# Moving softmax-denominator steps between iterations of an attention kernel's software pipeline

## The chip, the cores and the metric

The kernel runs on one core of one Trainium2 chip. The metric is the device time of one execution in microseconds. Before the change it is 2176.21 us, the median of 3 runs from 2170.61 to 2176.61. Five engines work on their own queues and wait for each other by semaphores. Here three of them matter: PE (TensorE, matmuls and transposes), ACT (ScalarE, exponentials and copies) and DVE (VectorE, products, reductions and copies). Each executes its instructions strictly in the order in which the program writes them.

## The reference, cut to what matters

Two residual layers: causal multi-head attention with an extra "null" key and value and a bias for relative positions, then a mixture of experts. The change is in the attention.

```python
# x: 4 batches x 1024 tokens x 512; 16 heads of 64
xn = ln(x, g_norm)
q  = l2norm(heads(xn @ Wq)) * q_scale
k, v = split(xn @ Wkv)            # one key/value head for all 16
k, v = l2norm(k) * k_scale, v     # the null key and value are put in front of them
sim  = q @ k.T * 8 + attn_bias    # bias by head and distance, causal mask
attn = softmax(sim)
x    = x + ln(heads_joined(attn @ v) @ Wout, g_out)
x    = x + moe(x)                 # from about 1430 us on
```

The softmax is computed unnormalized: weights exp(score) times exp(bias); their products with the values and their sums (denominators) are gathered side by side, and each head's output is multiplied by the reciprocal of its denominator at the end.

## The kernel before, in words

Each of the 4 batches is worked in 4 windows, d = 0 to 3. A window holds two pairs of heads (n0 and n0 + 1), 10 iterations `it`, two fills F in each; a pair has 10 fills, numbered f = 0 to 9, so that F = 10 n + f. A fill is a stretch of up to 512 queries against 128 keys for both heads of a pair. A fill goes through: scores on PE (L852, into one of two score banks), exp on ACT (L575, into one of four E buffers), weighing by the bias on DVE (L1247), and, one iteration later, values (L880, 64-column matmuls into bank 0 of psV) and sums (L892, 32-column matmuls into bank 1 of psV) on PE. In each iteration PE runs the scores of two fills and then the values and sums of the two fills before them.

A half-head m (a pair's queries 0 to 511 at fills 0 to 2, 512 to 1023 at fills 3 to 9) begins with the null key's part: L872 puts the null value's part into bank 0, the two matmuls L875 the null key's part of the denominators into bank 1. At its end come: `ev` (DVE, L1255: the values copied out of bank 0), `den` (ACT, L581: the denominators copied out of bank 1), `r0` (ACT, L586 and L587: a first reciprocal by log and exp), `rr` (DVE, L1259 and L1261: one Newton step), `rx0` and `rx1` (ACT, L597: each four copies that spread one half of the reciprocals), `norm` (DVE, L1269: the product). The next half-head of a bank may only start once `ev` and `den` are done.

Beside the fills, windows d < 3 prepare the next window's queries: `Qa`, `Qb` (PE, L915, the projection), `sq`, `red`, `y`, `qn` (norms, on ACT and DVE: L608, L1275 and L1276, L613 and L614, L47 to L1283), `TQo` and `TQe` (PE, L934, transposes for the odd and the even pair of heads), `hi_o` and `hi_e` (ACT, L622) and `lo_o` and `lo_e` (DVE, L1290), which copy these out as high and low parts. `pz`, `nexp`, `pn` (L1297, L626, L1305) make the null key's weights, `NT` (PE, L944) transposes them at the next window's start, and `eh` (ACT, L633 and L634) and `el` (DVE, L1311) copy these. In window d = 3 of the first three batches the next batch's tokens are normalized and transposed instead (`T`, L961; `xh`, L647; `xl`, L1339) and its keys and values projected (`kv`, L971; `kvc`, L1345). The last batch's d = 3 has only steps that prepare the experts' weights.

Where these steps stand is not worked out by a scheduler: tables name, for an engine, the iteration and one of three places ("pre", "mid" and "end") at which a step is written: before the iteration's first fill, between its two, and after the second. PE_Q (d < 3) and PE_X (d = 3) are PE's, ACT_D and ACT_L and DVE_D and DVE_L hold the denominator steps of ACT and DVE, ACT_Q and DVE_Q the query steps. The number beside a denominator step is the half-head counted from the window's first: 0 to 3 for its own, -1 for the previous window's last, -2 for the one before that. Where one place has steps from several tables, `together` puts them in the order of its arguments (the query table first for d < 3).

After a batch's last window comes its epilogue: the last denominator steps (half-head 15 of the batch), the key transposes' copy for the next batch (`kTc`), the output product `Y` (PE, L1015) of operands made by `aoh` (ACT, L671) and `aol` (DVE, L1382), layer norm and router logits; there `kn` is DVE's chain for the next batch's keys (L47 to L1365).

Of the kernel before, what the change touches and what calls it, by code (L numbers as in the profile page):

```python
# [187 lines left out]
def fill_width(f):  # L188
# [6 lines left out]
PE_Q = {(1, "pre"): (("TQo", 0), ("Qa", 0)), (2, "mid"): (("TQo", 1), ("Qb", 0)), (3, "end"): (("Qa", 1),),  # L195
        (4, "end"): (("Qb", 1),), (5, "end"): (("Qa", 2),), (6, "pre"): (("Qb", 2),), (7, "mid"): (("Qa", 3),),
        (8, "end"): (("TQe", 0), ("Qb", 3)), (9, "end"): (("TQe", 1),)}
PE_X = {(1, "pre"): (("T", 0), ("TQo", 0)), (2, "mid"): (("TQo", 1),), (3, "pre"): (("T", 1),), (3, "end"): (("T", 2),),
        (4, "pre"): (("T", 3),), (4, "end"): (("kv", 0),), (5, "end"): (("T", 4),), (6, "pre"): (("T", 5), ("T", 6)),
        (6, "end"): (("T", 7),), (7, "mid"): (("kv", 1),), (8, "pre"): (("kv", 2),), (8, "end"): (("Qa", 0),), (9, "end"): (("Qb", 0),)}  # L200
# [62 lines left out]
def attention(nc, a, sb, dr, sem, psum, out):  # L263

    e = {n: sem(n) for n in EVENTS}
# [92 lines left out]
    with block_ctx as block:  # L358
# [150 lines left out]
        def _(act):  # L509
# [177 lines left out]
            def windows(b, more):  # L687
                for d in range(4):
# [7 lines left out]
                    table = together(head, ACT_Q, ACT_D) if d < 3 else together(head, ACT_D, ACT_L)  # L696
# [65 lines left out]
            for b in range(B):  # L762
# [9 lines left out]
                r0(16 * b + 15)  # L772
                if more:
                    for i in range(4):
                        kTc(b + 1, i)
                for i in range(NT):
# [4 lines left out]
                    if i < 2:  # L781
                        rx(16 * b + 15, i)
# [19 lines left out]
        def _(pe):  # L802
# [334 lines left out]
        def _(dve):  # L1137
# [274 lines left out]
            def windows(b, more):  # L1412
                for d in range(4):
# [8 lines left out]
                    table = together(head, DVE_Q, DVE_D) if d < 3 else together(head, DVE_D, DVE_L)  # L1422
# [106 lines left out]
            for b in range(B):  # L1529
# [9 lines left out]
                rr(16 * b + 15)  # L1539
                if more:  # L1540
                    vals(b + 1)
                for i in range(NT):
# [3 lines left out]
                    if i == 2:  # L1546
                        norm(16 * b + 15)
# [734 lines left out]
```

## Time and profile before

| what | value |
| --- | --- |
| median of 3 runs | 2176.21 us (2170.61 to 2176.61) |
| profiled execution, its time | 2176.61 us |
| its span in the trace | 2174.9 us |
| PE busy | 2024.7 us, 93% of the span |
| DVE busy | 1258.8 us, 58% |
| ACT busy | 1031.9 us, 47% |
| scores, values and sums, busy on PE (L852, L880, L892) | 260.2, 294.2, 164.6 us |
| exp on ACT (L575), 320 instructions | 326.3 us |
| spreading copies on ACT (L597), 512 instructions | 211.5 us |
| weighing on DVE (L1247), 384 instructions | 356.9 us |

All times in rows are microseconds from the span's start unless marked ns. A timeline's row gives the start of an instruction (or of a run of like ones, with their count), its duration, engine, source line and what it writes from what. In brackets at its end stands how long the engine was idle just before, and which engine's instruction ended that; "issue" means that the trace names nothing. PE's ends are modelled and overlap the start of what follows. PEclk is the granted clock as a share of full speed. For line numbers see the code above.

### The profile page before, as it was taken

To read this page: it belongs to the slowest core of one execution; us is meant where nothing else is said; L and a number is where in the kernel's file an instruction comes from. 1 tells how busy PE (TensorE), PEld (TensorE's weight loads), DVE (VectorE), ACT (ScalarE), POOL (GpSimd) and SP (SyncE) were. 2 spreads that over 40 slices of the span, in tenths; PEclk is the share of its full clock that TensorE was granted. 3 is DMA by queue.
4 is the path that set the end of the run, shared out by engine and by line. 5 is a ranking of instruction groups with operands and counts; after the bars stand their busy time and mean duration, and the time that the engine had idled before them with its cause. 6 is when DMAs were issued, how large, how long until landed. Compare 5 with 4: busy or idle time off the path is not lost.

```text
span 2174.9 us, 36356 instructions
## 1 busy us (share of the span) xinstructions
PE 2024.7 (93%) x13358; PEld 1334.9 (61%) x13359; DVE 1258.8 (58%) x2577; ACT 1031.9 (47%) x1932; POOL 153.7 (7%) x219
## 2 busy tenths in 40 slices
PE   4679998999998999998999999989879999999898
PEld 2466665786665786665786664777744444444676
DVE  7757777666678666678666677763322222222466
ACT  3326776536777535777536788511112222222121
POOL 0000000000000000000000000015500000000553
PEclk9779999999999999999999999989999999999999
DMA  5143011134111134111134112359832222222586
GB/s 174 60 153 103 33 59 59 59 120 131 52 59 59 59 108 135 59 59 59 59 108 140 55 40 78 98 196 380 324 131 92 87 93 90 87 95 83 200 270 212
DMA packets 149601, 245.63 MB, mean 113 GB/s; under 512 B 19392, under 2 KB 69184, under 8 KB 147408
## 3 DMA queue, kind: packets, MB, share of 16 engines
q1 hardware_dynamic: 127472, 196.41, 27.6%
q0 software_dynamic: 10240, 33.56, 4.5%
q10 hardware_dynamic: 11744, 13.67, 1.8%
q8 instruction: 97, 1.59, 0.3%
q14 instruction: 48, 0.39, 0.1%
HBM read 155.45 MB, written 88.15 MB: 112 GB/s over the span
## 4 chain that ended last, share of the span: by engine, by line
PE 78%; DVE 11%; ACT 4%; issue 4%; DMA 3%; POOL 0%; SPq 0%; ACTq 0%; DVEq 0%; POOLq 0%
PE psS L2030 11%; PE psV L880 10%; PE psS L852 9%; PE psQ L915 8%; PE psS L1015 6%; PE psT L2054 6%; PE psV L892 6%; PE psS L1973 5%; PE psV L1015 2%; PE psV L2018 1%; PE psT L934 1%; PE psQ L971 1%; DMA xres<-x_rows 1%; ACT E L575 1%; DVE E L1247 1%
## 5 line engine op out<-in xcount | busy, mean ns | idle before, releaser
L1247 DVE TENSOR_TENSOR E<-E,EB 128x1024 f32<-128x1024 f32 (+3 forms) x384 | 356.9, 954 | 146.0 <-ACT E L575 145.0
L575 ACT ACTIVATE E<-psS,negc 128x1024 f32<-128x1024 f32 (+1 forms) x320 | 326.3, 1025 | 89.1 <-PE psS L852 85.8
L880 PE MATMUL psV<-E,V 128*64 128x512 f32 (+3 forms) x1536 | 294.2, 504 | 1.8 <-DVE E L1247 1.6
L852 PE MATMUL psS<-QT,KT 64*128 64x512 f32 (+3 forms) x2304 | 260.2, 362 | 2.8 <-ACT E L575 2.6
L2030 PE MATMUL psS<-wgu,xeT 128*128 x576 | 259.1, 592 | 0.0
L852 PEld LDWEIGHTS psS<-QT,KT 64*128 64x128 f32 x2304 | 187.7, 188 | 52.7 <-issue 16.8
L597 ACT ACTIVATE rs<-den 32x256 f32<-32x256 f32 x512 | 211.5, 413 | 13.1 <-DVE den L1261 7.0
L915 PE MATMUL psQ<-Wst,xnTh 128*128 128x256 f32 x896 | 178.9, 298 | 3.5 <-issue 2.4
L2188 DVE TENSOR_TENSOR lh<-psS,lh 128x256 f32<-128x256 f32 x72 | 30.6, 425 | 242.8 <-ACT lh L1925 242.8
L2030 PEld LDWEIGHTS psS<-wgu,xeT 128*128 128x128 f32 x576 | 103.9, 190 | 103.4 <-issue 103.3
L880 PEld LDWEIGHTS psV<-E,V 128*64 128x64 f32 x1536 | 91.9, 137 | 122.4 <-issue 100.4
L892 PE MATMUL psV<-E,V 128*32 128x256 f32 (+3 forms) x3072 | 164.6, 332 | 0.0
L915 PEld LDWEIGHTS psQ<-Wst,xnTh 128*128 128x128 f32 x896 | 140.5, 193 | 26.9 <-issue 21.6
L892 PEld LDWEIGHTS psV<-E,V 128*32 128x32 f32 x3072 | 75.4, 109 | 128.9 <-issue 108.2
L2054 PE MATMUL psT<-wd,heT 128*128 x288 | 135.6, 593 | 0.9 <-issue 0.9
L1925 ACT ACTIVATE lh<-psS 128x256 f32<-128x256 f32 x72 | 27.7, 384 | 220.5 <-PE psS L2030 220.5
L915 PE MATMUL psQ<-Wst,xnTl 128*128 128x256 f32 x448 | 127.3, 284 | 0.0
L1807 POOL MEMSET upper<- 128x128 f32 x1 | 0.2, 204 | 1368.3 <-PE psV L892 1368.3
L1973 PE MATMUL psS<-near,sguh 128*128 128x512 f32 x256 | 83.0, 403 | 5.4 <-DVE lh L2157 5.4
L1932 ACT ACTIVATE yo<-psT 128x512 f32<-128x512 f32 x72 | 43.0, 598 | 92.0 <-PE psT L2054 92.0
L915 PEld LDWEIGHTS psQ<-Wst,xnTl 128*128 128x128 f32 x448 | 86.4, 193 | 0.0
L1869 ACT ACTIVATE lh<-psS 128x512 f32<-128x512 f32 x32 | 19.1, 596 | 141.8 <-PE psS L1973 139.7
(320 smaller groups left out, 3421.0 us busy)
## 6 DMA issues: line engine op xcount, KB each, us to landing
EB<-bias_rows SPq DMA_DIRECT2D x32, 1024.0 KB, 6.2
sorted_rows<-zero SPq DMA_DIRECT2D x4, 4608.0 KB, 22.6
xe<-sorted_rows SPq DMA_DIRECT2D x72, 256.0 KB, 2.7
expert_rows<-yo SPq DMA_DIRECT2D x72, 256.0 KB, 2.0
Wst<-wq_parts SPq DMA_DIRECT2D x16, 1024.0 KB, 8.4
xtok<-in_x SPq DMA_DIRECT2D x8, 1024.0 KB, 9.4
xt<-in_x SPq DMA_DIRECT2D x32, 256.0 KB, 3.0
x_rows<-y SPq DMA_DIRECT2D x32, 256.0 KB, 2.0
```

The lines of the kernel that those rows point to most:

```text
L575: act.activation(E[:, F % 4, :, 0:w], psS[F % 2][:, :, 0:w], ACT.Exp, bias=sb["negc"][:]).then_inc(e["exp_made"], 1)
L597: ins = act.activation(blocks(rs0[to:to + QD, 512 * (m % 2):512 * (m % 2 + 1)], x), rc[at:at + QD, m % 2].rearrange("p (n q) -> p n q", q= ...
L852: ins = pe.matmul(psS[F % 2][:, h, at:at + w], KT[rows, ks, j * P:(j + 1) * P], QT[rows, n % 2, qs, q:q + w], start=(s == 0), stop=(s == 2))
L880: pe.matmul(psV[DH * h:DH * (h + 1), 0, q - 512 * c:q - 512 * c + w], V3[:, j, 0:DH], E[:, F % 4, h, at:at + w], start=False, stop=(f + 1 ...
L892: ins = pe.matmul(psV[rows, 1, to:to + w // 2].rearrange("p (n q) -> p n q", q=DH), V3[:, j, DH:DH + QD], blocks(E[:, F % 4, h, at:at + w] ...
L915: ins = pe.matmul(q_bank(X)[:, 256 * i:256 * (i + 1)], xn_hl[x][:, k, t * P:(t + 1) * P], Wst[buf][:, w, k], start=(k + s == 0), stop=(k = ...
L1015: ins = pe.matmul(y_bank(t), (AOh, AOl)[x][:, t % 2, g], (sb["Woh"], sb["Wol"])[w][:, g], start=(g + s == 0), stop=(g == 7 and s == 2))
L1247: ins = dve.tensor_tensor(E[:, F % 4, :, at:at + w], E[:, F % 4, :, at:at + w], EB[n % 2][:, :, q - P * j:q - P * j + w], ALU.mult)
L1932: act.activation(yo[:, r % 2, :], self.Y[1], ACT.Copy).then_inc(c["yo_made"], 1)
L1973: ins = pe.matmul(ps.rearrange("p (u t) -> p u t", t=P), sgu[w_][:, k, at_ + q * P:at_ + (q + 1) * P], x[:, x_, :, k], start=(k + s == 0), ...
L2030: ins = pe.matmul(G[u], xeT[:, u, k, :], wgu[:, bass.ds(x, 1), k, :].rearrange("p a n -> p (a n)"), start=(k == 0), stop=(k == KD - 1))
L2054: ins = pe.matmul(Y[1], heT[:, u, k, :], wd[:, bass.ds(x, 1), k, :].rearrange("p a n -> p (a n)"), start=(k == 0), stop=(k == MD // P - 1))
```

## The change

It moves steps to other places; nothing is added to or removed from what is computed.

- PE, `values` and `sums`: the two matmuls L875 and the wait for `den_made` ahead of them go from behind L872, ahead of the half-head's first values, to the head of `sums`, ahead of the half-head's first sums (64 places: fills 0 and 3 of 32 pairs).
- PE_Q: TQo0 from (1, pre), ahead of Qa0, to (1, mid). PE_X: TQo0 to (1, mid), T1 to (3, mid), T3 to (4, mid), T6 to (6, mid), Qb0 to (9, mid).
- ACT_D: rx0 and rx1 of half-head 2 from the next window's iteration 1 to (9, pre) and (9, mid) of their own; those of half-head -1 from (3, pre) and (3, end) to (2, mid) and (3, pre); those of half-head 1 half an iteration later; r0 of half-head 2 from (7, end) to (8, mid). ACT_L, which held half-head 2 for d = 3, goes.
- DVE_D: rr of half-head 2 from (8, pre) to (8, end), behind red 3; norm of half-head 1 from (8, pre) to (8, mid), of half-head -1 from (4, pre) to (3, end), ahead of rr 0; norm of half-head 2 from the next window's (2, end), and from (9, mid) for d = 3, to (9, end). DVE_L goes.
- Epilogue: ACT runs both rx of half-head 15 right behind its r0, ahead of the kTc copies; DVE its norm right behind rr, ahead of the next batch's value steps.

```diff
-ACT_D = {(0, "end"): (("den", -1),), (1, "pre"): (("rx0", -2),), (1, "mid"): (("r0", -1),), (1, "end"): (("rx1", -2), ("hi_o", 0)),
...
+         (8, "mid"): (("r0", 2),), (9, "pre"): (("rx0", 2),), (9, "mid"): (("rx1", 2),)}
...
                 r0(16 * b + 15)
+                for part in range(2):
+                    rx(16 * b + 15, part)
                 if more:
                     for i in range(4):
                         kTc(b + 1, i)
...
-                    if i < 2:
-                        rx(16 * b + 15, i)
...
                     pe.matmul(psV[:, 0], sel[:, 3 * (n % 2)], cols, start=True, stop=False, skip_group_check=True)
-                    pe.wait_ge(e["den_made"], 2 * n + c)
-                    for x in range(2):
-                        pe.matmul(psV[:, 1, 0:256].rearrange("p (n q) -> p n q", q=DH), sel[:, 3 * (n % 2) + 1 + x],
-                                  blocks(cols, x), start=(x == 0), stop=False, skip_group_check=True)
...
             def sums(F):
 
-                f = F % NF
+                n, f = divmod(F, NF)
+                if f in (0, 3):
+                    pe.wait_ge(e["den_made"], 2 * n + f // 3)
+                    cols = eT[:, 512 * (f // 3):512 * (f // 3 + 1)]
+                    for x in range(2):
+                        pe.matmul(psV[:, 1, 0:256].rearrange("p (n q) -> p n q", q=DH), sel[:, 3 * (n % 2) + 1 + x],
+                                  blocks(cols, x), start=(x == 0), stop=False, skip_group_check=True)
...
                 rr(16 * b + 15)
+                norm(16 * b + 15)
                 if more:
                     vals(b + 1)
...
-                    if i == 2:
-                        norm(16 * b + 15)
```

How instructions stand in the queues: the changed kernel's line numbers differ by a few, so that L622 of before is L620 there, L608 is L606, L613 and L614 are L611 and L612, L597 is L595, L575 is L573, L626 is L624; on PE L880 is L874, L872 is L870 and L875 is L884.

ACT at the end of window d = 1 of the second batch, before (rs is what L597 spreads the reciprocals into):

```order
L622 ACTIVATE QT<-psT 128x512
L608 ACTIVATE qn<-psQ 128x512
L613 ACTIVATE small<-small 128x8
L614 ACTIVATE small<-small 128x8
L575 ACTIVATE E<-psS,negc 128x1024
L626 ACTIVATE small<-small,negc 128x32
L575 ACTIVATE E<-psS,negc 128x2x256
L622 ACTIVATE QT<-psT 128x512
L575 ACTIVATE E<-psS,negc 128x1024
```

Between the query norm's last exp (L614) and the next window's first exp stand two exps, nexp and the query copy. ACT at the same place with the change:

```order
L620 ACTIVATE QT<-psT 128x512
L606 ACTIVATE qn<-psQ 128x512
L611 ACTIVATE small<-small 128x8
L612 ACTIVATE small<-small 128x8
L595 ACTIVATE rs_88<-den 32x4x64 x4
L573 ACTIVATE E<-psS,negc 128x1024
L624 ACTIVATE small<-small,negc 128x32
L595 ACTIVATE rs_88<-den 32x4x64 x4
L573 ACTIVATE E<-psS,negc 128x2x256
L620 ACTIVATE QT<-psT 128x512
L573 ACTIVATE E<-psS,negc 128x1024
```

Two groups of four copies into rs now stand ahead of the last two exps of the window, where there were none.

DVE at the same place, before:

```order
L1259 SCALAR_TENSOR_TENSOR den<-den 128x256
L1261 SCALAR_TENSOR_TENSOR den<-den 128x256
L1269 SCALAR_TENSOR_TENSOR AO<-AO,rs_88 128x512
L1247 TENSOR_TENSOR E<-E,EB_79 128x1024 x2
L1290 TENSOR_TENSOR QT<-psT,QT 128x512
L1275 TENSOR_REDUCE small<-qn 128x8
L1276 TENSOR_SCALAR small<-small 128x8
L47 TENSOR_TENSOR small<-small 128x8
```

L1259 and L1261 (`rr`) stand two fills ahead of `red`. DVE with the change:

```order
L1275 TENSOR_REDUCE small<-qn 128x8
L1276 TENSOR_SCALAR small<-small 128x8
L1259 SCALAR_TENSOR_TENSOR den<-den 128x256
L1261 SCALAR_TENSOR_TENSOR den<-den 128x256
L47 TENSOR_TENSOR small<-small 128x8
L48 TENSOR_TENSOR small<-small 128x8
L49 TENSOR_SCALAR small<-small 128x8
L50 TENSOR_TENSOR small<-small 128x8
```

L1259 and L1261 (`rr`) stand behind `red` (L1275, L1276), ahead of the query norm's steps.

PE in iteration 1 of the next window, before, around TQo0 (L934) and the start of Qa0 (L915):

```order
L852 MATMUL psS<-QT,KT 128x256 x6
L852 MATMUL psS<-QT,KT 128x512 x6
L934 MATMUL psT<-ident,qn 128x128 x4
L915 MATMUL psQ<-Wst_63,xnTh 128x256 x2
L915 MATMUL psQ<-Wst_63,xnTl 128x256
```

TQo0 follows the scores at once. PE a little further on, before, from the end of Qa0 over the null key's part:

```order
L915 MATMUL psQ<-Wst_63,xnTl 128x256
L872 MATMUL psV<-eT,sel 128x512
L875 MATMUL psV<-eT,sel 128x256 x2
L880 MATMUL psV<-E,V_84 64x512 x2
L880 MATMUL psV<-E,V_84 64x384 x2
L880 MATMUL psV<-E,V_84 64x128 x2
L892 MATMUL psV<-E,V_84 32x256 x4
```

The null key's three matmuls stand together, ahead of the 64-column values. PE with the change, from the end of Qa0 on:

```order
L915 MATMUL psQ<-Wst_63,xnTh 128x256 x2
L915 MATMUL psQ<-Wst_63,xnTl 128x256
L870 MATMUL psV<-eT,sel 128x512
L874 MATMUL psV<-E,V_84 64x512 x2
L934 MATMUL psT<-ident,qn 128x128 x4
L874 MATMUL psV<-E,V_84 64x384 x2
L874 MATMUL psV<-E,V_84 64x128 x2
L884 MATMUL psV<-eT,sel 128x256 x2
L892 MATMUL psV<-E,V_84 32x256 x4
L892 MATMUL psV<-E,V_84 32x192 x4
```

TQo0 (L934), which stood ahead of all of Qa0, stands between the values of two fills, and the pair `psV<-eT,sel` of 256 columns between values and sums.

## Rows read from the trace of the kernel before

**Rows 1.** Windows: stretch, us, busy us by engine, PEclk, DMA, GB/s.

```profile
600.13:660.36 60.23, 59.85 (x567) 37.81 (x566) 45.48 (x86) 45.70 (x88) 0.00 (x0) 1.00 0.17 54
```

**Rows 2.** PE timeline: start, us, engine, line, operation, out<-in, count, [idle <- releaser].

```profile
600.13 1.79 PE L852 MATMUL psS<-QT,KT 64*128 64x512 f32 x18
601.88 0.60 PE L944 MATMUL psT<-ident,small 128*4 128x128 f32 x4
...
606.49 0.63 PE L934 MATMUL psT<-ident,qn 128*128 128x128 f32 x4
607.42 0.47 PE L915 MATMUL psQ<-Wst,xnTh 128*128 128x256 f32 x2 [0.30 <-issue]
...
608.56 0.40 PE L915 MATMUL psQ<-Wst,xnTh 128*128 128x256 f32 x2
608.80 0.28 PE L915 MATMUL psQ<-Wst,xnTl 128*128 128x256 f32 x1
...
609.15 0.40 PE L875 MATMUL psV<-eT,sel 128*128 128x256 f32 x2
609.48 1.94 PE L880 MATMUL psV<-E,V 128*64 128x512 f32 x12
```

**Rows 3.** Timeline of ACT over the same boundary between windows.

```profile
597.28 1.10 ACT L575 ACTIVATE E<-psS,negc 128x1024 f32<-128x1024 f32 x1
599.31 0.33 ACT L626 ACTIVATE small<-small,negc 128x32 f32<-128x32 f32 x1 [0.93 <-DVE small L1297]
599.54 0.67 ACT L575 ACTIVATE E<-psS,negc 128x512 f32<-128x512 f32 x1
600.24 0.60 ACT L622 ACTIVATE QT<-psT 128x512 fp32r<-128x512 f32 x1
```

**Rows 4.** Timeline of DVE over the same boundary.

```profile
596.72 0.17 DVE L1276 TENSOR_SCALAR small<-small 128x8 f32<-128x8 f32 x1
...
600.39 0.69 DVE L1247 TENSOR_TENSOR E<-E,EB 128x512 f32<-128x512 f32 x1
601.00 0.19 DVE L1305 TENSOR_TENSOR small<-small,enull 128x32 f32<-128x32 f32 x1
601.10 0.68 DVE L1290 TENSOR_TENSOR QT<-psT,QT 128x512 fp32r<-128x512 f32 x1
```

**Rows 5.** Lines of one batch: count | busy us, mean ns | idle before.

```profile
L597 ACT ACTIVATE rs<-den 32x256 f32<-32x256 f32 x120 | 49.6, 413 | 2.4 <-DVE den L1261 1.0
L1261 DVE SCALAR_TENSOR_TENSOR den<-den 128x256 f32<-128x256 f32 x15 | 6.4, 425 | 0.5
```

**Rows 6.** Timeline of PE in the last window of a batch.

```profile
663.09 0.60 PE L944 MATMUL psT<-ident,small 128*4 128x128 f32 x4 [0.95 <-DVE small L1305]
...
677.62 0.47 PE L872 MATMUL psV<-eT,sel 128*128 128x512 f32 x1 [1.42 <-issue]
...
703.01 0.63 PE L961 MATMUL psQ<-ident,xtok 128*128 128x128 f32 x4 [2.17 <-DVE kvs L1345]
704.07 1.09 PE L961 MATMUL psT<-ident,xtok 128*128 128x128 f32 x4 [0.43 <-DVE xnTl L1339]
```

**Rows 7.** Waits of PE: engine, line, releaser: us in total, times, longest.

```profile
PE psV L872 <- DVE AO L1255: 2.0, 2, 1.1
```

**Rows 8.** Timeline of ACT and DVE ahead of the matmul at 677.62.

```profile
675.87 0.38 ACT L581 ACTIVATE den<-psV 128x256 f32<-128x256 f32 x1
676.83 0.68 DVE L1255 COPY AO<-psV 128x512 f32<-128x512 f32 x1
```

**Rows 9.** Timeline of DVE at the end of a batch.

```profile
731.21 0.69 DVE L1269 SCALAR_TENSOR_TENSOR AO<-AO,rs 128x512 f32<-128x512 f32 x1
...
736.68 1.22 DVE L1382 TENSOR_TENSOR AOl<-AO,AOh 128x1024 fp32r<-128x1024 f32 x1
```

**Rows 10.** Timeline of PE at the first output product of a batch.

```profile
737.96 0.79 PE L1015 MATMUL psS<-Woh,AOh 128*128 128x512 f32 x1 [2.02 <-DVE AOl L1382]
```

**Rows 11.** Window after that product's start.

```profile
737.97:741.38 3.41, 3.41 (x8) 2.73 (x9) 2.44 (x5) 0.85 (x4) 0.00 (x0) 0.50 0.00 0
```

More of the change, by code:

```diff
@@ L194 @@
 PE_TAIL = {(0, "pre"): (("T1", 6),), (0, "mid"): (("T1", 7), ("lg", 6)), (0, "end"): (("lg", 7),)}
[L195 removed]
+PE_Q = {(1, "pre"): (("Qa", 0),), (1, "mid"): (("TQo", 0),), (2, "mid"): (("TQo", 1), ("Qb", 0)), (3, "end"): (("Qa", 1),),
         (4, "end"): (("Qb", 1),), (5, "end"): (("Qa", 2),), (6, "pre"): (("Qb", 2),), (7, "mid"): (("Qa", 3),),
         (8, "end"): (("TQe", 0), ("Qb", 3)), (9, "end"): (("TQe", 1),)}
[L198 to L200 removed]
+PE_X = {(1, "pre"): (("T", 0),), (1, "mid"): (("TQo", 0),), (2, "mid"): (("TQo", 1),), (3, "mid"): (("T", 1),), (3, "end"): (("T", 2),),
+        (4, "mid"): (("T", 3),), (4, "end"): (("kv", 0),), (5, "end"): (("T", 4),), (6, "pre"): (("T", 5),), (6, "mid"): (("T", 6),),
+        (6, "end"): (("T", 7),), (7, "mid"): (("kv", 1),), (8, "pre"): (("kv", 2),), (8, "end"): (("Qa", 0),), (9, "mid"): (("Qb", 0),)}
@@ L207 @@
-ACT_L = {(8, "mid"): (("rx0", 2),), (9, "pre"): (("rx1", 2),)}
+ACT_D = {(0, "end"): (("den", -1),), (1, "mid"): (("r0", -1),), (1, "end"): (("hi_o", 0),), (2, "mid"): (("den", 0), ("rx0", -1)),
+         (2, "end"): (("hi_o", 1),), (3, "pre"): (("rx1", -1),), (3, "mid"): (("r0", 0),), (4, "mid"): (("rx0", 0),), (5, "mid"): (("rx1", 0),),
+         (5, "end"): (("den", 1),), (6, "mid"): (("r0", 1),), (7, "mid"): (("den", 2), ("rx0", 1)), (8, "pre"): (("rx1", 1),),
+         (8, "mid"): (("r0", 2),), (9, "pre"): (("rx0", 2),), (9, "mid"): (("rx1", 2),)}
@@ L215 @@
 DVE_D = {(0, "end"): (("ev", -1),), (1, "end"): (("lo_o", 0), ("rr", -1)), (2, "pre"): (("ev", 0),),
-         (2, "end"): (("norm", -2), ("lo_o", 1)), (3, "end"): (("rr", 0),), (4, "pre"): (("norm", -1),), (5, "end"): (("ev", 1), ("norm", 0)),
-         (6, "end"): (("rr", 1),), (7, "pre"): (("ev", 2),), (8, "pre"): (("rr", 2), ("norm", 1))}
-DVE_L = {(9, "mid"): (("norm", 2),)}
+         (2, "end"): (("lo_o", 1),), (3, "end"): (("norm", -1), ("rr", 0)), (5, "end"): (("ev", 1), ("norm", 0)), (6, "end"): (("rr", 1),),
+         (7, "pre"): (("ev", 2),), (8, "mid"): (("norm", 1),), (8, "end"): (("rr", 2),), (9, "end"): (("norm", 2),)}
 DVE_Q = {(2, "end"): (("red", 0),), (3, "pre"): (("qn", 0),), (4, "end"): (("red", 1),), (5, "pre"): (("qn", 1),),
@@ L695, in windows @@
                     head = (ACT_TAIL if b else {}) if d == 0 else ACT_N
-                    table = together(head, ACT_Q, ACT_D) if d < 3 else together(head, ACT_D, ACT_L)
+                    table = together(head, ACT_Q, ACT_D) if d < 3 else together(head, ACT_D)
                     if d < 3:
@@ L1421, in windows @@
                     head = (DVE_TAIL if b else {}) if d == 0 else DVE_N
-                    table = together(head, DVE_Q, DVE_D) if d < 3 else together(head, DVE_D, DVE_L)
+                    table = together(head, DVE_Q, DVE_D) if d < 3 else together(head, DVE_D)
                     if d < 3:
```

3 lines of the change are left out of this document (removed).

## The prediction

> **What bounds the kernel now.** I read the table of windows first: in a steady window of the attention part TensorE (PE) works 59.85 of 60.23 us at full clock, ScalarE (ACT) 45.70 and VectorE (DVE) 45.48 [rows 1]. So in a steady window a matmul or a wait that is added to PE's queue is paid for in full, and other engines' time costs only where PE waits for it. PE's timeline over a boundary between windows shows what it waits for: the scores of the next window's first two fills run from 600.13, the null transposes (L944) follow at 601.88, and the one idle time shown in this stretch is 0.30 us at 607.42 [rows 2]. ACT and DVE beside it show how thin the cover is: the exp of the window's last fill but one starts at 597.28, nexp at 599.31, the last fill's exp at 599.54, the query copy L622 at 600.24; DVE then needs 0.19 and 0.68 us (L1305, L1290) up to 601.78, and the null transposes, which wait for that, start 0.10 us later [rows 3, 4]. PE arrives there just in time. A microsecond put into ACT's queue ahead of 600.24 moves PE by a microsecond.
>
> **The change part by part.** The sum is made against the profiled execution, 2176.6 us (span 2174.9; the median is 2176.2, so the two agree).
>
> A. Boundaries. Two rx halves of the third half-head now stand among the last two exps of the same window, no longer in the next window's second iteration. One half is 4 copies of 413 ns, 1.65 us [rows 5]. Old chain: red's last step ends at 596.72 + 0.17 = 596.89 [rows 4]. New chain: rr (L1259, L1261) behind it, two operations of the same size at 0.425, to 597.74 [rows 5]; rx half 0 on ACT to 599.39; exp 1.10 to 600.49; nexp 0.33 to 600.82; rx half 1 to 602.47; exp 0.67 to 603.14 [rows 3, 5]; DVE's weighing of the last fill, 0.69 [rows 4], to 603.83; L1305 0.19 to 604.02; L1290 0.68 to 604.70 [rows 4]; null transposes at 604.80 where they were at 601.88 [rows 2]: +2.9 us. A second way: 3.30 us of copies come in, 0.46 is waited for rr (597.28 to 597.74), and only the idle time ahead of nexp, 0.93, can be used [rows 3]; 3.30 + 0.46 - 0.93 = 2.8. The scores of the second new fill wait for the last exp as well, yet end before 604.7. Boundaries of this shape: two in each batch, and in the last batch the third, which has no next-batch steps: 9 x 2.9 = 26.1. In the other three batches the third boundary already waits 0.95 us at the null transposes [rows 6]; DVE's longer queue there is late already, and the new lateness runs beside the old, so I take 2.9 - 0.9 = 2.0, x3 = 6.0. Together 32.1; bounds 0 (rival 1) and, with no idle time to use anywhere, 12 x (3.30 + 0.46) = 45.
>
> B. TQo0 (L934) goes from before Qa0 (L915) to behind the next fill's values. PE's slack up to Qa0 isn't work but a latency: null transposes to Qa0 is 607.42 - 601.88 = 5.54 us, set by the copies of those transposes on ACT and DVE, since PE waits at its end [rows 2]. Take TQo0 out, and that wait grows by as much; put it behind, and its time comes on top. Its row has 0.63 us, of which I take 0.55, since ends of PE overlap what follows (608.56 + 0.40 lies behind 608.80); and between matmuls of 64 columns it changes the array's shape twice more. What a change of shape costs: two matmuls of 256 columns take 608.80 - 608.56 = 0.24 us in the Q product; the pair L875, followed by the 64-column L880, takes 609.48 - 609.15 = 0.33 [rows 2]; so 0.1. B is 0.55 + 2 x 0.1 = 0.75, in the 8 windows with d = 1 and 2: 6.0; in the 8 others only the two changes, 1.6. Bounds 0 and 16 x 0.83 = 13.
>
> C. L875 leaves its place behind L872 (same shape) and goes ahead of the 32-column sums, between 64-column values and them. Each of 64 places gets one change of shape more; 8 are in B's stretch already, 56 x 0.1 = 5.6. Bounds: 0 to 56 x 0.33 (the whole pair exposed) = 18. The wait for the denominators moves with it; that would give time back only where it is the last to end. Yet where PE waits at L872 the waits name DVE's copy L1255, 2.0 us over two places [rows 7], and at 677.62, where no releaser is shown, ACT's den copy had ended at 675.87 + 0.38 = 676.25 while L1255 ended at 676.83 + 0.68 = 677.51, 0.11 ahead of the matmul [rows 6, 8]. L872 still waits for L1255. So the moved wait frees nothing.
>
> The Trainium skill (TensorEngine Tiling (Array Packing), Key Properties) says that changing the tiling mode drains TensorE. With a drain of 128 cycles (the Trainium skill, TensorE: Matmul & The Clock Gate, Step-by-step: what each phase is for) my estimate would be 0.053 us for a change at 2.4 GHz; by it C would be 3.0 instead of 5.6, and the 0.09 of the row [rows 2] speaks for the larger one.
>
> D. The rx halves of the previous couple's last half-head are one or two places earlier, at iteration 2 behind the first exp and at iteration 3 ahead of its own. There they push exps back by up to 1.65 us, where they formerly stood one exp later. PE's next scores need those exps; ACT has 60.23 - 45.70 = 14.5 us of idle time a window [rows 1] to catch up. Bounds 0 and 1.65 for each of the 8 windows (13.2); I take a third, 0.6: 4.8.
>
> E. Last window of three batches: at 677.62 L872 waits 1.42 us for L1255 [rows 6], in whose way rr stood; T1, T3, T6 and Qb0 are put between values, two changes of shape each; the norm of half-head -1 now precedes rr0 and the xl steps on which kv0, and then the transpose with the 2.17 us wait, depend [rows 6]. Gains and losses of a microsecond a window, which I net at +0.3: +1. Bounds: all of the 1.42 gone in three batches, -4.3; one more L1269 (0.69) and four pairs of changes in each, 3 x 1.5 = +4.5.
>
> F. End of a batch. The norm of half-head 14 (L1269) stood at 731.21, ahead of the weighing of the last fill; L1382, which releases the first output product after 2.02 us of waiting, came at 736.68 behind the key chain [rows 9, 10]. Now norm stands behind that weighing, and behind an rx half that delays the last exp by 1.65. The key chain on DVE shifts with it: 0.69 + 1.65 less the idle time that ACT has there, about 1.5; and the four rx copies of half-head 15 ahead of kTc add 0.3: 1.8 x 4 = 7.2. Bounds 0 and 4 x (1.65 + 1.65 + 0.69) = 16.
>
> G. Clock. Behind the 2.02 us wait of rows 10 the granted clock is 0.50 (1.2 GHz) for 3.41 us [rows 11]; behind the wait of 0.95 the null transposes ran as fast, 0.60, as at 601.88 [rows 2, 6]. At a boundary PE will wait some 2 us for the last exp and 0.7 at the null transposes. Half speed over 3.41 us loses 1.7 us of work, of which the room ahead of Qa0 (B: 0.30 + 0.55) hides half: 0 to 0.9 for each of 11 boundaries; I take 0.4: 4.4.
>
> Sum: 32.1 + 7.6 + 5.6 + 4.8 + 1 + 7.2 + 4.4 = 62.7; 2176.6 + 62.7 = 2239.
>
> **The rivals.** Rival 1: the copies are hidden. ACT is idle for a quarter of a window, and copies gone from the next window's start let it run ahead there; then PE pays only for the changes of shape: 64 x 0.1 + 16 x 2 x 0.1 = 9.6, so 2186. For it: ACT's 14.5 us of idle time [rows 1], and the copies it no longer has ahead of the first weighted fills. Against it: rr isn't ready until 597.74, so of that idle time only 0.93 lies where the copies now are [rows 3, 4].
>
> Rival 2, the other side: faster. With the copies gone from iteration 1 and the denominators asked for later, PE's waits at the head of a couple fall away: 0.30 x 8, 1.42 x 3 and some 0.43 x 3 at T6's present place, the second row of L961 [rows 2, 6], 8.0: 2169. It decides from the point where ACT reaches the last exp before PE needs it; by rows 3 and 4 it would have to lose less than 0.1 us there. The denominators were not late [rows 7, 8].
>
> Rival 3: worse. D at the full length of a half (13.2 in place of 4.8), G at 0.9 (9.9 in place of 4.4) and F at 3 us a batch (12 in place of 7.2): +18.7, 2258. For it: the 2 us wait resembles those that halved the clock [rows 10, 11].
>
> **How the numbers follow.** Forecast 0.64, rival 3 0.20, rival 1 0.09, rival 2 0.07. Predicted is 2239. Range: the forecast's own spread runs from A at two thirds (-10.7) with B and C at half (-6.6), 2222, to rival 3's 2258; widened at the low end for the terms D to G at nothing (-17.4) to 2204 and at the high end by a third of rival 3's surplus to 2264, it leaves out rivals 1 and 2, 0.16. What a measurement can tell from no change is about 0.3%, 6.5 us: faster by more 0.06, within it 0.03 (rival 2 that saves less, and rival 1 with cheaper changes), slower by more 0.91.
>
> **What would show it.** Right: the steady windows' length grows from 60.2 to about 65; PE waits behind ACT's exp and at L944 at each boundary, 2 to 3 us in sum; ACT's rx copies stand between red's end and the last exp; the pair L875 and its neighbours take 0.1 more; the idle time ahead of Qa0 is near 0.9. A is wrong if the null transposes still follow the scores at once, B if the idle time ahead of Qa0 stays at 0.3, C if the values and sums of a fill take no longer in sum, F if the first output product waits no longer than 2.02. The prediction as a whole is wrong if a steady window stays at 60 to 61 us.

## The result, and the profile after

The changed kernel takes 2249.43 us (median of 4 runs, 2248.3 to 2253.66) against 2176.41 us (4 runs): ratio 1.0346, 95% interval 1.0323 to 1.0368, so 3.2 to 3.7% slower. Its profiled execution has a span of 2248.5 us, 73.6 us longer than the one before. The prediction said 2239, that is 62.7 us longer, in a range from 2204 to 2264: the sign, the main mechanism (A) and the range came true, and the size was 11 us short. D came to nothing, and C, F and G were too small.

The windows of two steady stretches (d = 1 and d = 2 of the second batch, from the scores of their first fill to the next window's), and a short one inside the second (columns as in [rows 1]):

```profile
558.34:623.74 65.40, 62.57 (x564) 38.02 (x564) 42.72 (x77) 45.69 (x86) 0.00 (x0) 0.97 0.15 49
623.74:689.17 65.43, 62.57 (x566) 38.17 (x566) 45.67 (x86) 46.02 (x88) 0.00 (x0) 0.97 0.16 50
627.04:630.45 3.41, 3.26 (x20) 1.75 (x18) 2.45 (x5) 1.46 (x3) 0.00 (x0) 0.50 0.59 157
```

The window that took 60.23 us [rows 1] takes 65.43. PE is idle for 2.86 us of it, where it was for 0.38, and its busy time is 2.72 us longer although its instructions are the same. Of these, 0.88 are there at full clock too (60.73 less 59.85, in the first run below), from the changes of shape; the rest goes with the stretch at clock 0.50. ACT's busy time has hardly changed; the copies were moved, not added.

PE over the boundary between the two windows, as in [rows 2] (L850 are the scores, L944 the null transposes, L915 Qa0, L870 and L884 the null key's parts, L934 TQo0, L874 values, L892 sums):

```profile
623.74 0.96 PE L850 MATMUL psS<-QT,KT 64*128 64x512 f32 x6 [0.40 <-ACT E L573]
626.38 1.32 PE L850 MATMUL psS<-QT,KT 64*128 64x384 f32 x12 [1.67 <-ACT E L573]
627.85 1.01 PE L944 MATMUL psT<-ident,small 128*4 128x128 f32 x4 [0.15 <-issue]
...
634.22 0.47 PE L915 MATMUL psQ<-Wst,xnTh 128*128 128x256 f32 x2 [0.63 <-issue]
...
635.71 0.39 PE L870 MATMUL psV<-eT,sel 128*128 128x512 f32 x1
636.03 1.08 PE L874 MATMUL psV<-E,V 128*64 128x512 f32 x4
637.04 0.66 PE L934 MATMUL psT<-ident,qn 128*128 128x128 f32 x4
637.63 1.08 PE L874 MATMUL psV<-E,V 128*64 128x384 f32 x8
638.64 0.50 PE L884 MATMUL psV<-eT,sel 128*128 128x256 f32 x2
639.08 1.08 PE L892 MATMUL psV<-E,V 128*32 128x256 f32 x24
```

The two waits for ACT's exp, 0.40 and 1.67 us, were not there before. What holds that exp up stands on ACT, beside it (L595 are the copies, L573 exp, L624 nexp, L620 the query copy), and on DVE (L1259 and L1261 are rr, L1247 the last weighing, L1305 pn, L1290 the query copy's low part):

```profile
620.85 1.70 ACT L595 ACTIVATE rs<-den 32x256 f32<-32x256 f32 x4 [0.34 <-DVE den L1261]
622.58 1.11 ACT L573 ACTIVATE E<-psS,negc 128x1024 f32<-128x1024 f32 x1
623.59 0.31 ACT L624 ACTIVATE small<-small,negc 128x32 f32<-128x32 f32 x1
623.92 1.69 ACT L595 ACTIVATE rs<-den 32x256 f32<-32x256 f32 x4
625.64 0.69 ACT L573 ACTIVATE E<-psS,negc 128x512 f32<-128x512 f32 x1
626.22 0.59 ACT L620 ACTIVATE QT<-psT 128x512 fp32r<-128x512 f32 x1
```

```profile
619.86 0.17 DVE L1276 TENSOR_SCALAR small<-small 128x8 f32<-128x8 f32 x1
619.94 0.42 DVE L1259 SCALAR_TENSOR_TENSOR den<-den 128x256 f32<-128x256 f32 x1
620.39 0.42 DVE L1261 SCALAR_TENSOR_TENSOR den<-den 128x256 f32<-128x256 f32 x1
...
626.36 0.69 DVE L1247 TENSOR_TENSOR E<-E,EB 128x512 f32<-128x512 f32 x1 [1.34 <-ACT E L573]
626.97 0.19 DVE L1305 TENSOR_TENSOR small<-small,enull 128x32 f32<-128x32 f32 x1
627.07 0.68 DVE L1290 TENSOR_TENSOR QT<-psT,QT 128x512 fp32r<-128x512 f32 x1
```

This is the chain that the prediction wrote down, link by link: red's end, rr, four copies, exp, nexp, four copies, exp, weighing, L1305, L1290. The null transposes start 0.10 us behind L1290's end (627.07 + 0.68 = 627.75), as they did before. From L1276 to the null transposes it takes 627.85 - 619.86 = 7.99 us; before, 601.88 - 596.72 = 5.16 [rows 2, 4]. The difference is 2.83, and 2.9 was forecast.

The last window and the end of a batch, on PE, as in [rows 6, 10]: the null value's L870, T5 and the first output product L1015:

```profile
708.51 0.47 PE L870 MATMUL psV<-eT,sel 128*128 128x512 f32 x1 [0.27 <-issue]
...
734.82 0.63 PE L961 MATMUL psQ<-ident,xtok 128*128 128x128 f32 x4 [2.17 <-DVE kvs L1345]
...
771.72 0.79 PE L1015 MATMUL psS<-Woh,AOh 128*128 128x512 f32 x1 [3.66 <-DVE AOl L1382]
```

The wait at the null value's part shrank from 1.42 to 0.27 us, the one at T5 is what it was, and the one at the output product grew from 2.02 to 3.66.

**Where the 73.6 us are.** I compared the start of the same matmul in both traces, stage by stage:

| stage | forecast | measured |
| --- | --- | --- |
| A: 12 boundaries, last scores to null transposes | 32.1 | 33.4 (2.83 at seven of the nine steady ones, 3.98 and 3.05 at the others; 2.1 to 2.35 ahead of d = 3) |
| G: null transposes to Qa0, 8 windows | 3.2 | 6.2 (0.54 to 0.83 each) |
| B: Qa0 to the next pair's scores, 8 windows | 6.0 + 0.8 of C | 7.4 (0.93 each) |
| C: every further place of L875 in d = 0 to 2, 36 places | 3.6 | 6.4 (0.17 to 0.21 at each of 34, none at two in the first batch) |
| D: earlier rx of half-head -1 | 4.8 | 0.0 |
| d = 3 behind the null transposes, three batches (E, with their part of C and G) | about 4 | 4.4 |
| d = 3 of the last batch, to the last fill's values | about 2.4 | 5.1 |
| F: from the last fill's values to the next batch's third pair of scores, three batches | about 6 | 7.6 (1.5, 1.65 and 4.5) |
| ahead of the first window and in its first two iterations, and behind the last | about 0.3 | 3 |

### The profile page after: what moved, and what is told of

Same layout as the page of the kernel before. It is cut to its first block, busy times and chain, and to the rows that moved or that the text cites. A ratio compares the mean times of both kernels' runs of the same rounds, so it can differ in the third digit from the quotient of the medians.

```text
span 2248.5 us, 36356 instructions
## 1 busy us (share of the span) xinstructions
PE 2068.8 (92%) x13358; PEld 1340.2 (60%) x13359; DVE 1260.7 (56%) x2577; ACT 1036.3 (46%) x1932; POOL 153.6 (7%) x219
## 3 DMA queue, kind: packets, MB, share of 16 engines
q8 instruction: 97, 1.59, 0.3%
## 4 chain that ended last, share of the span: by engine, by line
PE 74%; DVE 10%; ACT 6%; issue 5%; DMA 4%; POOL 0%; SPq 0%; ACTq 0%; DVEq 0%; POOLq 0%
PE psS L2029 11%; PE psV L874 10%; PE psS L850 8%; PE psQ L915 8%; PE psS L1015 6%; PE psT L2053 5%; PE psV L892 5%; PE psS L1972 4%; ACT rs L595 2%; PE psV L1015 2%; ACT E L573 2%; DMA xres<-x_rows 2%; PE psV L2017 1%; PE psQ L971 1%; PE psV L884 1%
## 5 line engine op out<-in xcount | busy, mean ns | idle before, releaser
L1247 DVE TENSOR_TENSOR E<-E,EB 128x1024 f32<-128x1024 f32 (+3 forms) x384 | 359.9, 955 | 192.8 <-ACT E L573 191.7
L573 ACT ACTIVATE E<-psS,negc 128x1024 f32<-128x1024 f32 (+1 forms) x320 | 328.1, 1026 | 116.4 <-PE psS L850 112.8
L874 PE MATMUL psV<-E,V 128*64 128x512 f32 (+3 forms) x1536 | 305.9, 514 | 4.0 <-DVE E L1247 4.0
L850 PE MATMUL psS<-QT,KT 64*128 64x512 f32 (+3 forms) x2304 | 266.6, 367 | 29.2 <-ACT E L573 29.2
L850 PEld LDWEIGHTS psS<-QT,KT 64*128 64x128 f32 x2304 | 189.7, 191 | 83.9 <-ACT E L573 41.4
L595 ACT ACTIVATE rs<-den 32x256 f32<-32x256 f32 x512 | 211.9, 414 | 31.1 <-DVE den L1261 25.0
L915 PE MATMUL psQ<-Wst,xnTh 128*128 128x256 f32 x896 | 178.7, 298 | 4.9 <-issue 4.1
L874 PEld LDWEIGHTS psV<-E,V 128*64 128x64 f32 x1536 | 91.1, 140 | 126.2 <-issue 101.9
L892 PE MATMUL psV<-E,V 128*32 128x256 f32 (+3 forms) x3072 | 165.1, 333 | 0.0
L915 PEld LDWEIGHTS psQ<-Wst,xnTh 128*128 128x128 f32 x896 | 140.1, 193 | 32.1 <-issue 24.2
L892 PEld LDWEIGHTS psV<-E,V 128*32 128x32 f32 x3072 | 75.7, 109 | 106.6 <-issue 77.3
L915 PE MATMUL psQ<-Wst,xnTl 128*128 128x256 f32 x448 | 127.0, 284 | 0.0
L1015 PE MATMUL psS<-Woh,AOh 128*128 128x512 f32 x192 | 80.9, 421 | 11.0 <-DVE AOl L1382 11.0
L1255 DVE COPY AO<-psV 128x512 f32<-128x512 f32 x64 | 44.1, 690 | 75.9 <-PE psV L892 75.5
L915 PEld LDWEIGHTS psQ<-Wst,xnTl 128*128 128x128 f32 x448 | 86.3, 193 | 0.0
```

Source lines behind the costliest of these rows:

```text
L573: act.activation(E[:, F % 4, :, 0:w], psS[F % 2][:, :, 0:w], ACT.Exp, bias=sb["negc"][:]).then_inc(e["exp_made"], 1)
L595: ins = act.activation(blocks(rs0[to:to + QD, 512 * (m % 2):512 * (m % 2 + 1)], x), rc[at:at + QD, m % 2].rearrange("p (n q) -> p n q", q= ...
L850: ins = pe.matmul(psS[F % 2][:, h, at:at + w], KT[rows, ks, j * P:(j + 1) * P], QT[rows, n % 2, qs, q:q + w], start=(s == 0), stop=(s == 2))
L874: pe.matmul(psV[DH * h:DH * (h + 1), 0, q - 512 * c:q - 512 * c + w], V3[:, j, 0:DH], E[:, F % 4, h, at:at + w], start=False, stop=(f + 1 ...
L892: ins = pe.matmul(psV[rows, 1, to:to + w // 2].rearrange("p (n q) -> p n q", q=DH), V3[:, j, DH:DH + QD], blocks(E[:, F % 4, h, at:at + w] ...
L915: ins = pe.matmul(q_bank(X)[:, 256 * i:256 * (i + 1)], xn_hl[x][:, k, t * P:(t + 1) * P], Wst[buf][:, w, k], start=(k + s == 0), stop=(k = ...
```

## The experiments

All are compared with the kernel before run on the same chip; line numbers differ by a few between kernels.

**The third half-head's copies put back.** The changed kernel, with this edit undone in windows d = 0 to 2 (and DVE's norm 2 with it):

```diff
-... (1, "mid"): (("r0", -1),), (1, "end"): (("hi_o", 0),), ...
+... (1, "pre"): (("rx0", -2),), (1, "mid"): (("r0", -1),), (1, "end"): (("rx1", -2), ("hi_o", 0)), ...
...
-... (8, "mid"): (("r0", 2),), (9, "pre"): (("rx0", 2),), (9, "mid"): (("rx1", 2),)}
+... (8, "mid"): (("r0", 2),)}
+ACT_L = {(9, "pre"): (("rx0", 2),), (9, "mid"): (("rx1", 2),)}
```

> The changed kernel, with one part undone in windows d = 0 to 2: rx0 and rx1 of the third half-head go back to the next window's iteration 1, its norm to (2, end); d = 3 stays as changed. Theory (the copies between the last two exps make PE late at each boundary): the 12 boundaries lose the 33.4 us that the trace of the changed kernel has there, and the 6.2 us by which the stretch from the null transposes to Qa0 ran longer behind the halved clock; 2249 - 40 = about 2210, a steady window near 61.7 us, no clock of 0.50 after the boundaries. Rival (the earlier rx of half-head -1, or the reordered rr and norms, cost the time): the boundaries stay late, above 2235.

Measured: 2209.11 us, ratio 1.0173 (1.0156 to 1.0190). PE over the same boundary, and the window behind it:

```profile
609.46 1.79 PE L852 MATMUL psS<-QT,KT 64*128 64x512 f32 x18
...
611.32 0.60 PE L946 MATMUL psT<-ident,small 128*4 128x128 f32 x4
```

```profile
609.46:671.28 61.82, 60.73 (x567) 37.64 (x566) 45.56 (x86) 45.94 (x88) 0.00 (x0) 1.00 0.16 52
```

The null transposes follow the scores at once, as before, the window is back to 61.82 us and full clock. The 1.59 us that are left of its growth are what B and C forecast in kind: 0.93 from Qa0 to the next scores, somewhat under 0.2 at each of three places of L875, and 0.11 at the boundary. The boundaries, with what follows from their waits, are some 38 of the 73 us by the two ratios (1.0346 less 1.0173, times 2176). The rival falls: rr 2 at (8, end), the reordered norms of the other half-heads and the earlier rx of half-head -1 are all still in this kernel.

**The same part alone.** The kernel before, with r0, rr, rx and norm of the third half-head at the new places and nothing else:

```diff
-... (8, "pre"): (("rr", 2), ("norm", 1))}
-DVE_L = {(9, "mid"): (("norm", 2),)}
+... (8, "pre"): (("norm", 1),), (8, "end"): (("rr", 2),), (9, "end"): (("norm", 2),)}
```

(with the edit of ACT_D above, made instead of undone).

> The kernel before, with that one part alone: r0, rr, rx0, rx1 and norm of the third half-head at the places of the changed kernel (d = 0 to 3), everything else as before. Theory: null transposes 2.8 us later at each steady boundary, about 2 later where d = 3 follows, half clock behind it; TQo0 still stands ahead of Qa0, so the wait there takes up part of the clock's loss; 2176 + 33 + 3 to 6 + 2 for the end of a batch = 2214 to 2218. Rival 1 of the prediction (ACT's idle time hides the copies): 2176 to 2182.

Measured: 2217.41 us, ratio 1.0213 (1.0196 to 1.0230), which is 43 to 50 us. The 38 to 42 that were expected hold for the two profiled spans (2213.6 less 2174.9 = 38.7), not for the ratio; the runs do not tell what makes the difference. PE at two successive boundaries, and the windows behind them:

```profile
552.44 1.07 PE L850 MATMUL psS<-QT,KT 64*128 64x384 f32 x12 [1.67 <-ACT E L573]
553.92 0.60 PE L942 MATMUL psT<-ident,small 128*4 128x128 f32 x4 [0.41 <-issue]
...
615.51 1.14 PE L850 MATMUL psS<-QT,KT 64*128 64x384 f32 x12 [1.67 <-ACT E L573]
616.99 1.01 PE L942 MATMUL psT<-ident,small 128*4 128x128 f32 x4 [0.34 <-issue]
```

```profile
552.40:555.80 3.40, 2.95 (x28) 2.11 (x30) 3.13 (x5) 2.28 (x4) 0.00 (x0) 1.00 0.44 112
...
616.38:619.80 3.42, 3.08 (x16) 1.50 (x16) 2.25 (x3) 1.47 (x3) 0.00 (x0) 0.50 0.54 160
```

The null transposes come 2.83 us later at each of these boundaries, so ACT's idle time hides nothing beyond the 0.93 counted: rival 1 falls. The two boundaries have the same wait, 1.67 us, and only one of them the lower clock. In all four batches of this trace the clock falls at the boundaries ahead of d = 2 and d = 3 and not at the one ahead of d = 1; the stretch from the null transposes to Qa0 is then 0.83 us longer (1.49 in the first batch) ahead of d = 2, and no longer ahead of d = 1.

**One of the two groups.** The changed kernel, with rx1 of the third half-head and its norm back in the next window, rx0 left at (9, pre).

> The changed kernel, with rx1 of the third half-head (one of its two groups of four copies) back in the next window's iteration 1 and its norm at (2, end); rx0 stays ahead of the last exp but one. Theory: 0.46 for rr plus 1.65 of copies less the 0.93 of idle time ahead of nexp = 1.2 us at a steady boundary where the changed kernel has 2.83; a wait of that length was followed by full clock in the kernel before (1.42 us), so the 0.8 us behind it go too: 2249 - 12 x 1.65 - 6 = about 2223. Rival (the clock is halved behind any wait at the boundary): 2229 and clock 0.50 there. Rival (the place of the last copies decides, not their length): all or nothing, 2249 or 2210.

Measured: 2218.81 us, ratio 1.0217 (1.0200 to 1.0234). PE at the boundary, and the window from there:

```profile
614.38 1.86 PE L852 MATMUL psS<-QT,KT 64*128 64x512 f32 x18 [0.40 <-ACT E L575]
617.05 0.60 PE L946 MATMUL psT<-ident,small 128*4 128x128 f32 x4 [0.81 <-DVE small L1307]
```

```profile
614.38:617.80 3.42, 2.60 (x25) 2.03 (x26) 3.42 (x6) 2.22 (x4) 0.00 (x0) 1.00 0.13 36
```

The null transposes are 1.4 us late instead of 2.83, and the clock stays full at all boundaries but one (ahead of d = 2 of the first batch). The length of the copies sets the lateness, as the chain says; my 1.2 was short by 0.2.

**L875 alone.** The kernel before, with only the null key's part of the sums moved (the diff of `values` and `sums` above).

> The kernel before, with only L875 and the wait for the denominators moved from values to the head of sums. Theory now (a change of shape costs the wait for the running matmuls, 0.1, and again 0.1 in the first matmul of the new shape, whose weights could not be loaded ahead): 64 x 0.19 = 12 us slower. The prediction's price of 0.1: 6.4. Rival (the later wait lets sums start later without loss, so the move by itself gains): 0 to -4.

Measured: 2185.46 us, ratio 1.0070 (1.0054 to 1.0086), 12 to 19 us. In the trace nearly every place, wherever it stands, costs 0.19 to 0.21 us. The null value's matmul and the first values behind it:

```profile
612.51 0.39 PE L872 MATMUL psV<-eT,sel 128*128 128x512 f32 x1
612.83 1.94 PE L876 MATMUL psV<-E,V 128*64 128x512 f32 x11
```

And in the kernel before:

```profile
608.92 0.40 PE L872 MATMUL psV<-eT,sel 128*128 128x512 f32 x1
609.15 0.40 PE L875 MATMUL psV<-eT,sel 128*128 128x256 f32 x2
609.48 0.65 PE L880 MATMUL psV<-E,V 128*64 128x512 f32 x2
```

There L872 and the pair took 609.48 - 608.92 = 0.56 together. Here L872 takes 0.32 up to the first values, and at its new place the pair takes 639.08 - 638.64 = 0.44 (by the rows of the changed kernel above): 0.76, or 0.20 more. In the pair itself the second matmul follows the first by 0.22 at the new place, by 0.12 at the old one. So the second half of the price hides behind the start: the new shape's first matmul begins 0.1 late and holds the next one up by 0.1 again. No gain from the later wait appears at these places.

**The pair split.** As that run, with its second matmul behind the sums of its fill:

```diff
+                if f in (0, 3):
+                    pe.matmul(psV[:, 1, 0:256].rearrange("p (n q) -> p n q", q=DH), sel[:, 3 * (n % 2) + 2],
+                              blocks(cols, 1), start=False, stop=False, skip_group_check=True)
                 ins.then_inc(e["pv_made"], 1)
```

> As the run with L875 alone moved, but the second matmul of the pair stands behind the sums of its fill instead of ahead of them: two changes of shape more at the 32 places of fill 0, one more at the 32 of fill 3, the same matmuls. Theory (0.2 for each change): 32 x 0.4 + 32 x 0.2 = 19 us over that run, 31 over the kernel before. Prediction's 0.1 for each: 9.6 over that run. Rival (the cost belongs to the place between values and sums, not to the change of shape): no more than that run.

Measured: 2199.19 us, ratio 1.0139 (1.0121 to 1.0157), 26 to 34 us over the kernel before. By the starts in the trace a place with two further changes of shape costs 0.54 in all, one with a single further change 0.38: 0.17 to 0.19 for each. The price belongs to the change of shape, not to the place.

**TQo0 alone.** The kernel before, with TQo0 of PE_Q at (1, mid).

> The kernel before, with only TQo0 of PE_Q moved from (1, pre) to (1, mid), in the 12 windows d = 0 to 2. Theory: in d = 1 and 2 PE then waits some 0.8 us instead of 0.30 ahead of Qa0 and pays for TQo0 behind it, with two changes of shape: 0.93 - 0.19 = 0.74 for each of 8 windows, and 0.4 for each of the 4 with d = 0: 7.5 us slower. Rival (the wait ahead of Qa0 is work of PE's own and shrinks when TQo0 leaves): only the changes of shape, 12 x 0.4 = 4.8, or less.

Measured: 2184.28 us, ratio 1.0054 (1.0041 to 1.0067), 9 to 15 us; in its trace each window with d = 1 or 2 is 0.73 to 0.75 us longer. Qa0 now:

```profile
607.57 0.48 PE L915 MATMUL psQ<-Wst,xnTh 128*128 128x256 f32 x2 [1.01 <-issue]
```

The idle time ahead of Qa0 is 1.01 where it was 0.30 [rows 2]: what TQo0 leaves is taken by the wait. These eight windows make 5.9 us. Where the rest of the interval's 9 to 15 comes from, the runs do not tell: the trace is 2.4 us late at the last values and 8 at its end, and nothing was moved behind the last values.

**The epilogue alone.** The kernel before, with rx and norm of half-head 15 at once.

> The kernel before, with only the epilogue's part of the change: rx of half-head 15 right behind its r0, norm right behind rr. The prediction gave it 0.3 us for each of 4 batches; 4 x 1.65 = 6.6 if the four copies delay the key transposes' copies in full. Rival (the epilogue's early norm helps the output product): up to 4 us faster. I expect 1 to 3 us slower, within what can be told.

Measured: 2172.24 us, ratio 1.0003 (0.9993 to 1.0012): no difference. The growth at the first output product thus comes from the third half-head's copies and norm, as the run with these alone shows too (1.6, 3.0 and 2.8 us from the last values to the next batch's first scores). The first output product of the run with the epilogue alone, whose wait is the old one:

```profile
737.50 0.50 PE L1015 MATMUL psS<-Woh,AOh 128*128 128x512 f32 x1 [2.01 <-DVE AOl L1382]
737.84 0.39 PE L1015 MATMUL psS<-Wol,AOh 128*128 128x512 f32 x1
```

Run alone, the four parts make 0.0213 + 0.0070 + 0.0054 + 0.0003 = 0.0340 of the whole change's 0.0346. The parts that no run has alone (the earlier rx of half-head -1, the reordered norms, the moves of PE_X) leave no growth that can be told: from the five intervals I estimate the difference as good to some 8 us.

**The waits of the kernel before taken out.** If lateness on ACT and DVE costs what it seems to, then the waits that PE has in the kernel before are worth as much. The kernel before, with none of the change:

```diff
-PE_X = {(1, "pre"): (("T", 0), ("TQo", 0)), ...
+PE_X = {(1, "pre"): (("TQo", 0), ("T", 0)), ...
...
-... (5, "mid"): (("xn", 5), ("xn", 6)),
-(5, "end"): (("kvc", 0), ("xn", 7), ("xl", 4)), (6, "mid"): (("xl", 5),), ...
+... (5, "mid"): (("xn", 5), ("xn", 6), ("kvc", 0)),
+(5, "end"): (("xl", 4),), (6, "mid"): (("xn", 7), ("xl", 5)), ...
...
-... (9, "end"): (("kn", 0),)}
+... (9, "end"): (("aol", 0), ("kn", 0))}
```

(and ev 1 with norm 0 to (6, pre), xl 0 with xn 2 to (2, pre), xr 0 to (9, end), aol 0 ahead of sw 5).

> The kernel before, with none of the change, but with steps moved that PE waits for in the kernel before. DVE: kvc0 to (5, mid), xl4 ahead of ev1 and norm 0, xl0 and xn2 behind ev0, xr0 from (9, mid) to (9, end), aol 0 of the epilogue ahead of the key chain (and of sw5 in the last batch). PE: TQo0 ahead of T0 in d = 3. What each wait of the trace before is worth if it goes: 2.0 at the first output product and 1.7 of halved clock behind it, 2.2 and 0.4 at T5 and T6 and 1.6 of halved clock, 1.0 of the 1.42 at L872, 0.95 at the null transposes, 0.6 at T0, each in three batches: up to 10 x 3 = 31 us, 2140. Rival (the clock's loss stays, other waits take their place): half of it, 2155. Rival (all are hidden behind later waits): 2170.

Measured: 2150.16 us, ratio 0.9881 (0.9864 to 0.9898): 1.0 to 1.4% faster than the kernel before, and 4.5% below the changed one by the two ratios. T5 and the first output product:

```profile
690.48 0.66 PE L961 MATMUL psQ<-ident,xtok 128*128 128x128 f32 x4
...
722.15 0.50 PE L1015 MATMUL psS<-Woh,AOh 128*128 128x512 f32 x1
```

```profile
474.00:488.00 14.00, 14.00 (x132) 10.66 (x133) 7.44 (x11) 6.42 (x9) 0.00 (x0) 1.00 0.81 267
```

Neither waits any more. From the boundary ahead of d = 3 to the next batch's third pair of scores the three batches give 30 us by the starts of matmuls, nearly all that was expected; the last batch's d = 3 loses 2.4 again, and 2.1 are lost ahead of the first window. Between 157 and 1320 us this trace has no stretch at clock 0.50, so a part of the gain is the clock's.

**The tail too.** As that run, with the last transposes and logits of a batch behind the next batch's second pair of scores.

> As that run, and in d = 0 of batches 1 to 3 the last transposes of the batch before (T1 7), lg 6 and lg 7 go behind the second pair of scores, with their copies one iteration later on ACT and DVE. In the kernel before PE waits 0.99 us at that transpose and then runs 6.83 us at clock 0.50. Theory: the wait goes, and with it the halved clock: 3 x (1.0 + up to 3.4) = 3 to 13 us faster than the other run. Rival: the short matmuls there keep the clock low whatever the wait: 3 us or less.

Measured: 2162.31 us, ratio 0.9941 (0.9927 to 0.9954): slower than the run above, by 12 us, where 3 to 13 us faster were expected. PE at the start of the second batch, and a window there:

```profile
473.67 0.98 PE L852 MATMUL psS<-QT,KT 64*128 64x512 f32 x6 [1.14 <-ACT E L575]
474.57 0.65 PE L1028 MATMUL psT<-ident,y 128*128 128x128 f32 x4
```

```profile
476.58:483.41 6.83, 6.48 (x27) 5.21 (x28) 1.99 (x3) 0.88 (x2) 0.00 (x0) 0.50 0.62 179
```

The wait for DVE at the transpose is gone, and one of 1.14 us for ACT's exp stands in its place at the scores, and the clock is at 0.50 for 6.83 us, which it wasn't in the run above. The same happens in all three batches: the third pair of scores comes 3.6 us later in each than in the run above, 11 us of the 12. My theory of that place was wrong: in the run above the wait for DVE at that transpose is still there, 1.01 us, and the clock behind it is full.

## Why the prediction was right, and where it was not

The table's other rows fell short by 15 us in sum, and D was 4.8 too large; that these partly cancelled, so that the total is only 11 us off, is luck.

- A held. The step at a steady boundary was worked out as 2.9 us and measured 2.83; putting the copies back removed it (0.11 left), and the same part alone made it again. In the rows above PE waits 0.40 and 1.67 us for the exp and 0.15 at the null transposes, where some 2 and 0.7 were forecast. The reading behind it was that [rows 2 to 4] show no slack: PE reached the null transposes 0.10 us behind the copy L1290 that they wait for. The same 0.10 lies there with the change, where PE stands idle for them, so the slack was at most 0.10.
- B held: 0.75 forecast, 0.73 to 0.75 measured alone. Its working was right in sum only, which is luck: the wait rose by 0.71, not by 0.55, and behind the values TQo0's four transposes take 0.44 (their starts lie 0.11 apart) and the two changes of shape 0.15 each, where 0.55 and 0.1 were taken. The sign named for it, an idle time ahead of Qa0 near 0.9, is 1.01 in the runs at full clock; in the changed kernel it is 0.35 to 0.68 in the last three batches, and I put that down to the work ahead of it, which runs longer behind the halved clock.
- C was mis-sized. The step that failed is the price of a change of shape, read as 0.1 from the time between the pair L875 and the first L880 [rows 2]. That row shows only how much later the new shape starts. The other half sits behind the start, in the first matmul's time up to the second. Alone, L875 cost about 0.2 at each place, and the split run 0.17 to 0.19 for each further change; the 36 further places measured 6.4 where 3.6 were forecast. The argument that the wait for the denominators is not the late one held.
- The Trainium skill's rule (TensorEngine Tiling (Array Packing), Key Properties), that changing the mode drains the engine, agrees with these runs in kind; the prediction's estimate of 0.053 us from a drain of 128 cycles is about a third of the 0.15 to 0.2 that they show.
- D failed. It was to cost 0.6 us a window, a third of one group's length. In the changed trace, in d = 1 and 2 of the last three batches, the scores of iterations 3 to 6 are late by one and the same amount, to 0.01 us; the earlier copies stand at iterations 2 and 3. The run with the third half-head's copies put back, which keeps the earlier copies, shows the same at full clock. So something covers the earlier copies, most likely ACT's idle time; that was not tested by itself.
- E: the wait at L872 fell from 1.42 to 0.27, as its lower bound allowed, and the 0.43 ahead of T6 went; the rest of d = 3 took that back, 4.4 in three batches with C and G in it.
- F was undersized: 1.8 a batch forecast, 1.5, 1.65 and 4.5 measured up to the third pair of scores, and 2.5 over the last fill of the last batch. The 4.5 has a reason of its own. In the kernel before, the third batch's end was 3.0 us shorter than the first two up to that pair of scores, 1.5 of it up to the first pair: its output product waited the same 2.02 us, but at full clock behind the wait.

```profile
1065.89 0.50 PE L1015 MATMUL psS<-Woh,AOh 128*128 128x512 f32 x1 [2.02 <-DVE AOl L1382]
```

```profile
1065.89:1069.30 3.41, 3.41 (x15) 2.78 (x16) 2.76 (x6) 0.83 (x4) 0.00 (x0) 1.00 0.00 0
```

With the change all three ends are alike, and each has clock 0.50 for 6.83 us at its output product, where the prediction had 3.41 [rows 11] and priced none of it in F. F's mechanism, the norm behind the last weighing and the exp behind a group of copies, is confirmed by the run with that part alone; the 0.3 for half-head 15 was nothing.
- G was undersized. I took 0.4 for 11 boundaries; the stretch behind the null transposes is 0.54 to 0.83 longer in each of eight windows in the changed trace. In the run with one group it is no longer in the seven of them whose clock stayed full, and 0.83 in the eighth, whose clock fell. The term also left out the clock at other places: from the first window to the last values the clock is at 0.50 for 44 us in the trace before and for 92 in the changed one. Half of the difference, 24 us, is an upper bound by these traces of what the lower clock costs in all rows of the table together, since a part of it runs beside waits.
- Rivals 1 and 2 fell. Rival 3's price for D was wrong; its prices for F and G were on the right side of the forecast's.

## What to carry to other kernels

Before a step goes into an engine's queue, follow what is behind it to the engine that is full, and read the time by which that one's next need is met: here at most 0.10 us of slack at a place where the engine as a whole was idle for a quarter of its time. A wait that the busiest engine has already is worth looking for in the same way; taking them out by reordering the queues, mostly DVE's, gave 1.2%. On TensorE a matmul of another shape between two alike costs twice, when it comes and when they go on, so a stray step is best put beside its own shape.

## What the runs showed of the hardware that I had not expected

- A change of the matmul's shape costs 0.15 to 0.2 us here, 0.1 of it ahead of the first matmul and the rest behind its start.
- The clock's fall does not follow from the wait ahead of it alone. The same 1.67 us at the same place was followed by clock 1.00 in one window and by 0.50 (1.2 GHz) in the next, in the run with the third half-head alone. The first output product of a batch waited 2.02 us and ran at 0.50 [rows 10, 11]; in the run with the epilogue's part alone it waited 2.01 and its second matmul followed 0.34 us behind the first and the third 0.22 behind that, at full pace; and in the kernel before itself the third batch's waited 2.02 and ran at 1.00. What decides between them stays open.
